# Attention A: the first four heads' maxima added by matmuls, unread matmuls, and GpSimd's comparisons in pieces

**Profile.** The page is one execution under the profiler, slowest core; times in us unless marked ns, Lnnn a source line. Parts: engine busy times, 40 slices in busy tenths (PEclk is TensorE's granted clock), DMA queues, the critical chain, the costliest instruction groups (busy, mean ns, idle before and its releaser), DMA issues.

```text
span 297.1 us, 4749 instructions; the slowest of 8 cores (294.1 to 297.1 us)
## 1 busy us (share of the span) xinstructions
PE 257.4 (87%) x1615; PEld 215.4 (73%) x1615; DVE 211.5 (71%) x498; ACT 154.9 (52%) x315; POOL 139.3 (47%) x132
## 2 busy tenths in 40 slices
PE   7579761999997799599899999899988999898895
PEld 5458530856654578489799898699987989897784
DVE  7877892668826759875596978849688596847544
ACT  8653200666672243414596848268483676846242
POOL 9730197000000206873577669375693948271300
PEclk9959955699999999969799999599997999999998
DMA  6978997000001500430000402104020000000001
GB/s 149 256 222 113 119 117 81 1 6 2 2 3 64 221 0 1 159 127 0 0 3 0 160 1 69 57 0 159 2 95 32 0 3 0 0 2 0 0 3 35
DMA packets 7767, 16.83 MB, mean 57 GB/s; under 512 B 1280, under 2 KB 3840, under 8 KB 7744
## 3 DMA queue, kind: packets, MB, share of 16 engines
q1 hardware_dynamic: 6960, 15.42, 20.1%
q10 hardware_dynamic: 784, 1.11, 3.2%
HBM read 13.06 MB, written 0.26 MB: 45 GB/s over the span
## 4 chain that ended last, share of the span: by engine, by line
PE 49%; DVE 22%; issue 10%; DMA 7%; POOL 5%; ACT 4%; SPq 1%; ACTq 0%; DVEq 0%; POOLq 0%
PE psum L1127 9%; PE psum L1473 9%; DMA qs<-mT 5%; PE psum L1323 4%; PE psum L1499 4%; PE psum L1227 3%; DMA U<-in_wqk 3%; PE psum L1244 2%; PE psum L1138 2%; DVE kst L957 2%; PE psum L1207 2%; PE psum L1158 2%; PE psum L1335 2%; PE psum L1459 2%; DVE big_lo L906 2%
## 5 line engine op out<-in xcount | busy, mean ns | idle before, releaser
L815 DVE CUSTOM_DVE_ANT_0 xn<-psum,maskrow 128x512 f32<-128x512 f32 (+1 forms) x64 | 27.3, 487 | 12.9 <-PE psum L1207 12.5
L646 ACT ACTIVATE relu<-psum,bias,scale 128x256 f32<-128x256 f32 x64 | 31.8, 568 | 6.5 <-PE psum L1460 4.9
L414 POOL TENSOR_TENSOR w_lo<-w_raw,w_hi 128x512 fp32r<-128x512 f32 (+1 forms) x24 | 29.2, 1226 | 11.8 <-DVE w_hi L887 11.8
L577 ACT ACTIVATE U<-psum 128x512 f32<-128x512 f32 (+1 forms) x48 | 22.1, 531 | 23.4 <-PE psum L1232 23.4
L1473 PE MATMUL psum<-attn,vsb 128*128 128x256 f32 x128 | 32.5, 400 | 0.0
L950 DVE TENSOR_TENSOR attn<-relu 128x512 f32<-128x512 f32 x32 | 28.5, 896 | 4.5 <-ACT relu L646 4.4
L1473 PEld LDWEIGHTS psum<-attn,vsb 128*128 128x128 f32 x128 | 24.8, 203 | 3.0
L363 POOL TENSOR_TENSOR varied<-mv,eps 128x2 f32<-128x2 f32 (+1 forms) x8 | 1.6, 203 | 53.7 <-DVE mv L748 53.6
L449 POOL TENSOR_TENSOR kvinv<-kvss,expo 128x8 f32<-128x8 f32 x8 | 13.1, 1636 | 25.3 <-DVE kvss L996 25.3
L1227 PE MATMUL psum<-qs,ks 128*128 128x512 f32 (+1 forms) x64 | 18.3, 386 | 7.3 <-DMA qs<-mT 7.3
L464 POOL TENSOR_TENSOR g_lo<-gated,g_hi 128x256 fp32r<-128x256 f32 x16 | 12.7, 795 | 18.3 <-ACT g_hi L694 18.2
(11 more groups left out here) (208 smaller groups left out, 783.2 us busy)
## 6 DMA issues: line engine op xcount, KB each, us to landing
w_raw<-in_wb SPq DMA_DIRECT2D x8, 896.0 KB, 4.6
ffn_raw<-in_w SPq DMA_DIRECT2D x3, 768.0 KB, 10.3
qs<-U SPq DMA_DIRECT2D x12, 128.0 KB, 9.7
ks<-U ACTq DMA_DIRECT2D x8, 128.0 KB, 9.9
qw_raw<-in_wq SPq DMA_DIRECT2D x4, 256.0 KB, 5.5
U<-in_wqk SPq DMA_DIRECT2D x2, 384.0 KB, 7.2
xres<-in_x SPq DMA_DIRECT2D x2, 256.0 KB, 3.6
ks<-U SPq DMA_DIRECT2D x4, 128.0 KB, 12.0
```

The costliest lines, as they stand in the source:

```text
L414: pool.tensor_tensor(w_lo[p % 2][:, at], w_raw[p % 2][:, at], w_hi[p % 2][:, at].bitcast(F32), ALU.subtract).then_inc(w_lo_set, 1)
L577: act.activation(PT[:, k % 2, g, 512 * j:512 * j + n], bank[P2_BANKS[j][0]][:, 0:n], ACT.Exp, scale=float(DH) ** -0.5).then_inc(p2_exp, 1)
L646: act.activation(relu[hh][:, j, :], bank[SIM_BANKS[j // 2]][:, (j % 2) * OWN:(j % 2 + 1) * OWN], ACT.Relu, bias=bias[p % 2][:, j, hh:hh + ...
L815: last = dve.tensor_tensor_reduce(masked[:, (3 * n + j) % 2, c:c + w], bank[to][:, c:c + w], maskrow[:, S - w:S], 1.0, -3.0e38, ALU.add, A ...
```

**Timings so far.**

| | before |
|---|---|
| median of 3 runs | 299.36 us (299.10 to 299.99) |
| the profiled execution | 299.23 us, span 297.1 us |
| TensorE (PE), VectorE (DVE) busy | 87%, 71% of the span |
| ScalarE (ACT), GpSimd (POOL) busy | 52%, 47% of the span |
| chain that ended last: PE, DVE, issue, DMA | 49%, 22%, 10%, 7% |
| TensorE's granted clock, 34 to 36 us | 1.00 (PE busy 1.09 of 2 us) |
| 36 to 38 us | 0.55 (PE busy 1.77 of 2 us) |
| 38 to 40 us | 0.50 (PE busy 0.17 of 2 us) |
| 44 to 51 us | 0.50 (PE busy 0.97 of 7 us) |
| the DMA engines' busy share, 40 to 44 and 44 to 51 us | 1.07 and 0.85 |

**Reference program.**

```python
def _L0_attn_a_ref(x, Wq_sem, Wk_sem, Wq_geo, Wk_geo, Wv, Wo):      # x: (4, 512, 256), 16 heads of 16
    q = jnp.concatenate([q_sem, q_geo], axis=-1)                     # geo parts with rope
    k = jnp.concatenate([k_sem, k_geo], axis=-1)
    scores = jnp.einsum('bhqd,bhkd->bhqk', q, k).astype(jnp.float32) * scale
    scores = jnp.where(causal, scores, jnp.finfo(jnp.float32).min)
    attn = jax.nn.softmax(scores, axis=-1).astype(v.dtype)
    out = jnp.einsum('bhqk,bhkd->bhqd', attn, v)
    return out.transpose(0, 2, 1, 3).reshape(B, S, ATTN_DIM) @ Wo.T

def _quantize(w):
    gamma = jnp.mean(jnp.abs(w))
    return jnp.clip(jnp.round(w / (gamma + EPS)), -1.0, 1.0)
```

**Change tried.** For the first two pairs of heads (`DIRECT`), TensorE transposes the maxima tile by tile, ScalarE copies them into the four used rows of `mrow` (64 rows, the others zero), and four more matmuls a head in `scores2`, with `msel` as weights, add them to the scores. Eight unread matmuls stand ahead of the first head's scores and four behind each of the first four heads' first scores. GpSimd's three comparisons of 1,536 columns become eleven.

```diff
--- before.py
+++ after.py
@@ -36,6 +36,8 @@
 PIECE = 2
 KROWS = 3 * DH
 PIECES = H // PIECE
+DIRECT = GH // PIECE
+MK = 64
 MASKED = -1e30
 
 
@@ -100,6 +102,8 @@
         m2 = sb("m2", [P, MROWS * PIECE * TB], F32R)
         mT = sb("mT", [MROWS * PIECE * TB, P])
         rden = sb("rden", [P, TB, GH])
+        mrow = sb("mrow", [MK, DIRECT, S], F32R)
+        msel = sb("msel", [MK, PIECE, P], F32R)
 
 
         region = ExitStack()
@@ -187,8 +191,8 @@
         (pj_mm, pj_t, pj_rot, pj_hi, pj_lo, v_mm, v_out, vg_pad, ks_ones) = (sem(n) for n in (
             "pj_mm", "pj_t", "pj_rot", "pj_hi", "pj_lo", "v_mm", "v_out", "vg_pad", "ks_ones"))
         stack_in = [sem(f"stack_in{g}") for g in range(NG)]
-        (p1_mm, p1_red, m_split, m_tr, m_copied) = (sem(n) for n in (
-            "p1_mm", "p1_red", "m_split", "m_tr", "m_copied"))
+        (p1_mm, p1_red, m_split, m_tr, m_copied, msel_set, mrow_zero) = (sem(n) for n in (
+            "p1_mm", "p1_red", "m_split", "m_tr", "m_copied", "msel_set", "mrow_zero"))
         m_in = [sem(f"m_in{q}") for q in range(PIECES)]
         wb_in = [sem(f"wb_in{i}") for i in range(2)]
         (p2_mm, p2_exp, pv_mm, ot_copied, ot_tr, den_inv, att_set, at_tr, at_hi, at_lo, oa_mm, x_a) = (sem(n) for n in (
@@ -223,6 +227,8 @@
         PJ_BANKS = ((2, 3), (4, 5), (6, 7), (0, 1))
         STEPS = NG * GH
         LAG = 4
+        HALVED = [(slice(None), k, slice(c, c + FP // 2)) for k in range(KD) for c in (0, FP // 2)]
+        BELOW = (HALVED, HALVED, [(slice(None), slice(f, f + 2)) for f in range(0, NF, 2)])
         STACKED = 6 * 16
 
         PLAIN, SWAPPED = 0, 1
@@ -381,6 +387,12 @@
             pool.tensor_tensor(woa_lo[:, :, :].rearrange("p k c -> p (k c)"), woa_raw,
                                woa_hi[:, :, :].rearrange("p k c -> p (k c)").bitcast(F32), ALU.subtract).then_inc(wa_lo, 1)
 
+            pool.memset(mrow[:, :, :].bitcast(F32), 0.0).then_inc(mrow_zero, 1)
+            pool.wait_ge(ident_in, 16)
+            pool.tensor_tensor(msel[:, :, :], ident[0:MK, 0:PIECE].rearrange("p (h o) -> p h o", o=1).broadcast_to([MK, PIECE, P]),
+                               ident[0:MK, PIECE:2 * PIECE].rearrange("p (h o) -> p h o", o=1).broadcast_to([MK, PIECE, P]),
+                               ALU.add).then_inc(msel_set, 1)
+
             def thresholds():
                 pool.wait_ge(tot_out, 1)
                 pool.tensor_scalar(thr[:, 0, :], total[:, :], 1.0 / (FF * DM), Q_EPS, ALU.mult, ALU.add).then_inc(thr_set, 1)
@@ -390,7 +402,9 @@
                 pool.wait_ge(thr_set, 3)
 
             def below(w):
-                pool.tensor_scalar(quantized[w], raw[w], thr[:, 2, w:w + 1], None, ALU.is_lt).then_inc(below_set, 1)
+
+                for piece in BELOW[w]:
+                    pool.tensor_scalar(quantized[w][piece], raw[w][piece], thr[:, 2, w:w + 1], None, ALU.is_lt).then_inc(below_set, 1)
 
             thresholds()
             for w in range(3):
@@ -548,7 +562,11 @@
             def max_out(q):
                 k, g = divmod(PIECE * q, GH)
                 act.wait_ge(m_tr, q + 1)
-                if q >= 1:
+                if q < DIRECT:
+                    act.wait_ge(mrow_zero, 1)
+                    act.activation(mrow[0:MROWS * PIECE, q, :], bank[TR_BANK][0:MROWS * PIECE, :], ACT.Copy).then_inc(m_copied, 1)
+                    return
+                if q > DIRECT:
                     act.wait_ge(m_in[q - 1], 16)
                 act.activation(mT[:, :], bank[TR_BANK][0:MROWS * PIECE * TB, 0:P], ACT.Copy).then_inc(m_copied, 1)
                 act.wait_ge(m_copied, q + 1)
@@ -797,7 +815,7 @@
                 dve.tensor_tensor(parts[:, g, 1].bitcast(F32R), rot[:, g % 2, 1], parts[:, g, 0], ALU.subtract).then_inc(pj_lo, 1)
 
             def ternary(w):
-                dve.wait_ge(below_set, w + 1)
+                dve.wait_ge(below_set, sum(len(pieces) for pieces in BELOW[:w + 1]))
                 dve.scalar_tensor_tensor(quantized[w], raw[w], thr[:, 1, w:w + 1], quantized[w].bitcast(F32),
                                          ALU.is_gt, ALU.subtract).then_inc(wq_set, 1)
 
@@ -1192,6 +1210,9 @@
             pe.wait_ge(pj_t, 6)
             pe.matmul(bank[TR_BANK][:, 0:3], ones, asum[:, :], start=True, stop=True).then_inc(as_tot, 1)
 
+            pe.wait_ge(wa_hi, 2)
+            keep_warm(8, P1_BANKS[-1][0])
+
             def scores1(n):
 
                 k, g = divmod(n, GH)
@@ -1212,9 +1233,14 @@
             def scores2(u):
 
                 k, g = divmod(u, GH)
+                q = u // PIECE
                 if u % PIECE == 0:
-                    pe.wait_ge(m_in[u // PIECE], 16)
+                    if q < DIRECT:
+                        pe.wait_ge(m_copied, q + 1)
+                    else:
+                        pe.wait_ge(m_in[q], 16)
                     if u == 0:
+                        pe.wait_ge(msel_set, 1)
                         pe.wait_ge(bf_const, 2)
                         pe.wait_ge(v_out, 2)
                         pe.wait_ge(pj_t, 2 * NG)
@@ -1226,6 +1252,9 @@
                         w = S - jt * P
                         pe.matmul(to[:, c:c + w], ks[:, k, g, jt * P:(jt + 1) * P], qs[:, k, g, jt * P:S],
                                   start=(c == 0), stop=False, skip_group_check=True)
+                        if q < DIRECT:
+                            pe.matmul(to[:, c:c + w], msel[:, u % PIECE, :], mrow[:, q, jt * P:S],
+                                      start=False, stop=False, skip_group_check=True)
                         c += w
                     n = len(jts)
                     diagonals = to[:, 0:P] if n == 1 else to.rearrange("p (b c) -> p b c", c=P)[:, 0:4:3, :]
@@ -1255,6 +1284,12 @@
                     pe.wait_ge(m_copied, q)
                 if q >= 5:
                     pe.wait_ge(att_set, 1 if q < 7 else 2)
+                if q < DIRECT:
+                    by_tile = m2[:, :].bitcast(F32).rearrange("p (a t) -> p t a", t=TB)
+                    for t in range(TB):
+                        last = pe.transpose(bank[TR_BANK][0:MROWS * PIECE, t * P:(t + 1) * P], by_tile[:, t, :], ident)
+                    last.then_inc(m_tr, 1)
+                    return
                 pe.transpose(bank[TR_BANK][0:MROWS * PIECE * TB, 0:P], m2[:, :].bitcast(F32), ident).then_inc(m_tr, 1)
 
             def transpose_values(k):
@@ -1281,6 +1316,10 @@
                     transpose_values(n // GH - 3)
                 if n < STEPS:
                     scores1(n)
+                if n < LAG:
+                    if n == 0:
+                        pe.wait_ge(pj_t, 2 * NG)
+                    keep_warm(4, P2_BANKS[0][0])
                 if 0 <= n - LAG < STEPS:
                     scores2(n - LAG)
                 if n >= 2 and n % 2 == 0 and n // 2 <= PIECES:
```

**After the run.** The edit saved 1.7% of the run time.

| | before | after |
|---|---|---|
| median | 299.40 us (4 runs) | 294.02 us (4 runs, 293.71 to 294.79) |
| ratio to before, 95% interval | | 0.9827 (0.9806 to 0.9849) |
| the profiled execution | 299.23 us, span 297.1 us | 293.71 us, span 291.6 us |
| head 0's second score products start | 51.19 us | 41.25 us |
| head 4's second score products start | 61.07 us | 55.64 us |

What follows compares the result with a forecast made beforehand. TensorE was taken to wait for a transfer at the change and to bound the loop behind head 4. 6.2 + 2 + 2 - 2.3 - 0.2 = about 7.7 us off 299.4 gave 291.7 us, between 289.0 and 295.6.

Steps and rivals of the forecast that it cites:

- the 6.2 us of waiting: Before head 0's second score products: TensorE's idle wait for the maxima's DMA, 6.22 us, goes when that DMA is removed.
- about 2 us more by the shorter comparisons: VectorE's 8-column subtraction beside GpSimd's comparison falls from 2.93 to under 1 us, moving everything up to head 4's first products forward.
- the clock stays high and gives about another 2 us: Unread matmuls fill TensorE's gaps; the two heads in 51 to 57 us then save about 2 us.
- The forecast's way to a slower kernel: Clock falls anyway, added matmuls cost 4.3 us in all, head 4's stacked rows arrive late: 301 us; chance of slower 0.03.
- 1,280 columns for each of four heads, 0.58 us, 2.3 us in all: Cost of the added matmuls in the first four heads' second products, on the path, priced by columns at the high clock.
- the gain reaches the end: Behind head 4 TensorE bounds the loop (27.94 of 29 us busy) and nothing waits for an absolute time, so the gain lasts.

**Why the prediction was right in direction and high in size.**

**Main cause of what was measured.** The gain comes from the transfer that is gone: without it the second score products of head 0 start 9.94 us earlier (41.25 against 51.19 us), and with it put back for all pairs, the other two parts of the change kept, the kernel took 298.81 us against 298.83 for the one before. In the four heads with added products 4.5 us are given back. The larger part of that price is that each 64-row product stands between 128-row ones, and the weight loads at each change of height aren't hidden behind the product before: 1.19 us a head. With 128 rows in place of 64, and nothing else altered, the kernel took 289.81 us and not 294.02.

**That the 6.2 us of waiting go, and about 2 us more by the shorter comparisons: right, and 1.7 us too small.** The forecast moved the start by 8.2 us; it moved by 9.94. With the comparisons as three instructions again, the start was at 44.33 us: 6.9 us of the 9.94 come without the pieces, and 3.1 with them, where 2 were forecast (6.4 and 3.9 us by the median start of the eight cores). In that kernel VectorE's subtraction took 2.83 us and not 0.17, TensorE's clock fell for a while behind the 1.8 us of idle time that followed, and the time was 297.44 us. None of this shows while the transfer is there: with it put back for all pairs, it was issued 3.3 us earlier than in the kernel before and landed 0.9 us earlier, and the time didn't change. So what comes before the transfer was worth nothing until the transfer went. No run took out the transfer alone, without the two other parts.

The Trainium skill, page "SBUF — State Buffer", section on SBUF's two separate sides, says that a VectorE operation with two SBUF inputs and a GpSimd operation that reads SBUF exclude each other from a shared port pair for a whole instruction. The trace agrees that the subtraction, which reads two tiles in SBUF, is held up beside a long comparison, but not for the whole of it. It started at 37.37 us beside the first comparison (37.00 to 41.15) and ended at 40.30, 0.85 us before it. The next one, in the kernel before as well, started 1.1 us before the end of the second comparison (45.29, where the third takes over):

```profile
44.17 0.26 DVE L826 TENSOR_TENSOR m<-zero,mx 128x8 fp32r<-128x8 f32 x1
...
45.27 4.15 POOL L393 TENSOR_SCALAR w3q<-ffn_raw,thr 128x1536 fp32r<-128x1536 f32 x1
```

It ended at 44.43, again 0.86 us before the comparison did, and the same gap stands behind the first subtraction with three comparisons in the changed kernel (39.35 against 40.20). After the change a subtraction took 0.17 us beside pieces of 1.2 us and 0.35 us beside one of 1.55 us. What frees VectorE before the end was not tried, and no run names the port itself.

**That the clock stays high and gives about another 2 us: it did, and what it is worth was put too low.** The granted clock is 1.00 from 34 to 57 us, where in the kernel before it was 0.50 to 0.55 from 36 to 57 us. Without the unread products the kernel took 304.19 us, 10.2 us over the change. The clock fell on all eight cores between 34 and 40 us, and seven had it back by 50 us: the median core ended only 1.5 us later than with the change. But on the slowest one it came back only near 68 us, so that all four direct heads ran at 1.2 GHz there. The forecast's way to a slower kernel, the lower clock under the added products (301 us), is what that core did; with the unread products no core did it in four executions (292.7 us at most). The unread products stand in the chain of waits with 0.91 to 0.93 us a head; what they cost apart from the clock no run shows.

**The term that was wrong: "1,280 columns for each of four heads, 0.58 us, 2.3 us in all".** The second products of a direct head, one whose maxima are added by matmuls, take 2.74 us. With 128 rows they take 1.55 us, which is 0.64 us over the 0.91 of a head without added ones, so the columns were priced rightly and the rest, 1.19 us a head and 4.8 us in all, was not seen. Per head eight loads come at a change between 64 and 128 rows: four 64-row ones, which lengthen their products by 0.19, 0.20, 0.14 and 0.19 us, and four 128-row ones behind them, which do it by 0.09, 0.20, 0.08 and 0.09 us (the differences of the chain's pieces with 64 and with 128 rows; the 0.20 is the 128-column score product, 0.26 us against the 0.06 us that the 128-row chain leaves between 43.71 and 43.77). Most are of the size of the load: 0.18 and 0.19 us for 4-byte weights, 0.10 us for bf16. When the order was altered so that one 64-row product followed another and one 128-row product another, two of the eight vanished and the head took 2.34 us. So it is the change of height that costs, in both directions, and not the 64 rows themselves. On the core whose clock stayed at 1.2 GHz without the unread products, the 64-row load took 0.29 us and lengthened its 512-column product by as much (0.72 against 0.43 us): the price followed the duration of the load.

The Trainium skill, page "TensorE: Matmul & The Clock Gate", section on the stationary operand's load, gives the load's time by its columns, not its rows. The trace agrees: 0.18 us for 64 rows and 0.19 for 128. The Trainium skill, page "TensorE: Matmul & The Clock Gate", Part 3 on packing small matmuls, says in its list of what overlaps that a weight load overlaps a matmul in flight only when the row groups differ; in the text above that list it also lets a load to a background weight buffer go ahead. Here the measurement decides against the list: 128-row loads of 0.19 us are hidden behind 128-row products (a 512-column pair of load and product takes 0.24 us), and the exposed ones are those whose rows are only partly the same as those of the product before.

**The sum.** Forecast 7.7; plus 1.7 for the earlier start, minus 4.8 for the exposed loads and 0.2 for the columns (0.64 and not 0.58 us a head), gives 4.4 us; measured 5.4. Of the remaining 1.0 us, 0.4 are idle time: TensorE waited for the later pairs' transfers 1.1 us before (7.3 in all less the 6.2 of the first pair) and 0.7 after. Another 0.25 is the clock: the two heads at the lower level took 5.87 us before (51.19 to 57.06) against 2 x 1.81 for the next one at the upper level, 2.25 us and not 2. This split was worked out from the traces of the slowest cores and not tried by a run, and some 0.35 us are left open. That the time came so near the forecast is in part luck: a start 1.7 us better than forecast offset a third of the price that was not seen, and without it the time would have been about 295.7 us. That the gain reaches the end held: 5.43 us at head 4, 5.65 at the third group, 5.5 at the end.

**What to carry to other kernels.**

Price a matmul that is put between others by what its weight load does there, not by its columns alone. Here a short contraction padded with zero rows to the height of its neighbours (128) cost no more columns and hid its load (289.81 against 294.02 us); with one height side by side in one bank, two of eight exposed loads went. A wait for a transfer behind busy DMA engines can have a floor that nothing upstream lowers (3.3 us earlier at issue brought 0.9 at landing), so parts of a change upstream of it may show their worth only together with its removal. Where a stretch runs into dense work from a gap, look at the clock of all cores: the slowest one sets the time.

**What the runs showed of the hardware that had not been expected.**

- A change between 64-row and 128-row weights exposes the load in either direction: 0.14 to 0.20 us for 4-byte weights, 0.08 to 0.09 us for bf16 ones. Loads behind a product of their own height, 64 or 128 rows, were hidden.
- After a fall of TensorE's clock the way back differs by core in one execution: with the unread products left out, core 4 was at 1.00 by 50 us and core 6 at 0.50 until about 68 us, both with TensorE shown busy nearly all the time from 34 us on. What sets this was not tried.
- A VectorE subtraction of 8 columns that started beside GpSimd's comparison of 1,536 columns ended 0.85 us before the comparison did, whether it had waited 2.8 us (2.93 us in all) or 0.1 (0.26 us). Beside pieces of 384 columns it took 0.17 to 0.47 us.
- A transfer's landing followed the end of the load on the DMA engines and not its issue: issued at 38.01 us it took 12.24 us, issued at 41.27 us (in the kernel before) 9.87 us.
